# Other whole blocks, later pooling and another order of the splits in a pooled attention and quantized feed-forward kernel

## The chip, the cores and the metric

The kernel runs on one core of one Trainium2 chip. The core has TensorE (PE, matrix products into eight PSUM banks), VectorE (DVE), ScalarE (ACT), GpSimd (POOL) and SyncE (SP, whose queue issues most transfers). The metric is the time of one execution in microseconds on the device, as the median of several runs. The kernel before has a median of 1392.98 us in 3 runs (1390.27 to 1393.47).

## The reference

The input x is 16 batches of 512 rows by 512 columns. Each batch goes through a masked softmax pooling over its own rows, then through a feed-forward net with quantized weights:

```
attn_in = tanh(x @ W1 + b1)                 # 512 x 128
scores  = attn_in @ v                       # 512
p       = softmax(where(mask, scores, -1e30))   # mask: prefix, suffix or all but self
pooled  = (p @ x) / count(mask)
h       = layernorm(pooled) * gamma + beta
w1, w2  = (q - 128) * scale                 # one scale per group of 128 rows and column
y       = silu(h @ w1 + fc1_bias)           # 512 x 2048
z       = y @ w2 + fc2_bias                 # 512 x 512
out     = x + pooled + 0.5 * z
```

The precision is float32. Products are made with operands split into a high part (fp32r) and a rest: hi*hi + hi*lo + lo*hi.

## The kernel before, in words

All weights stay in SBUF. The hidden width 2048 is 16 blocks of 128, k = 0 to 15. A batch is 32 slots, numbered i, and block k's second product (fc2) stands in slots 2k and 2k+1, two of the four 128-row parts r of z in each. In each slot TensorE does, in this order: four matmuls of the first product (fc1) for two later blocks and one chunk c of the input width, then steps of the condition part of the next batches, then fc2 of block i // 2. fc1 runs five eighths of a group ahead: from slot 27 on it works for the next batch, and needs that batch's h, transposed and split (hT_hi, hT_lo), chunk by chunk.

Weights have one scale per group, and a scale's power of two is folded into the weight while its mantissa is applied to the running sum. For fc1 this is ScalarE's rescale of y_ps between chunks (L655). For fc2 the blocks in WHOLE are special: their weights are exact in the high part, so the matmul with w2_lo is left out (4 instead of 6 matmuls in a slot), and after such a block VectorE multiplies the four z banks by a ratio (rescale_z, L971). There are five whole blocks, so 20 such multiplications in a batch; the next block's fc2 on a bank waits for it. DVE runs rescale_z for block k in its slots 2k+1 and 2k+2.

The hidden value of a block goes PE (fc1) to ACT (silu, y_f, L649), ACT (y_hi, L566), DVE (y_lo, L962) and PE (fc2, L1208 waits for it). y_hi and y_lo have two buffers each, so y_hi of block k waits until fc2 of block k - 2 is done. In the code this is y_hi_part and split_y, and the lists of slots in `ffn` of each engine say where they stand.

The condition part is spread over the slots by hand-written tables, one per engine (PE_PLAN, ACT_PLAN, DVE_PLAN; a negative slot is one of the batch before; batch 1's steps run 4 slots later). Their names: TURN and XT transpose and split the columns of x, AT projects them, TANH and SC give the scores, SCAN, COLS, ROWMAX and ARGS on DVE make the exponents' arguments (L829 to L864), EXP the exponentials, PC and U split them, USUM and DSUM the sums, XS n splits row block n of x (L815 and L816), PZ n pools row block n (L1138 to L1143), which ACT writes to scratch (L627) and POOL adds to x (residual, L491), LN n takes its moments (L898), RSTD the inverse deviation (L902 to L913), and H normalises (L918). All DVE instructions stand in one queue in program order; an instruction that waits holds up all behind it.

From batch 2 on h is then turned by transfers: move_h on SP issues 16 of them (L440, scratch to h_cols) once H is done, DVE transposes 32 by 32 squares (TURNH, L925, four), ACT applies gamma and beta (AFFINE, L639), and DVE splits (SPLITH, L935 and L937). SP also issues the loads of x by columns for the batch after (L374, 16 transfers into x_cols), once the pooling has used the x splits that share their memory: eight ahead of move_h and eight behind it.

While batch 0 runs, the remaining weights are made (DVE_LATE and ACT_LATE: D1, D2 and L2 on DVE, W2 on ACT), in pieces given by UNITS1 and UNITS2.

Of the kernel before, what the change touches and what calls it, by code (L numbers as in the profile page):

```python
# [18 lines left out]
def build(nc, x, itok, cond_w, cond_b, cond_v, gamma, beta, fc1_q, fc1_s, fc1_b, fc2_q, fc2_s, fc2_b, out):  # L19
# [3 lines left out]
    ND = D // P  # L23
    NF = F // P
    UNITS1 = ((0, 2), (2, 3), (3, 4), (4, 6), (6, 8), (8, 10), (10, 12), (12, 16))
    UNITS2 = ((0, 1), (1, 2), (2, 3), (3, 4), (4, 6), (6, 8), (8, 9), (9, 11), (11, 12), (12, 16))
    WHOLE = (0, 1, 3, 9, 10)
    EARLY = 3
    SEGMENTS = ((2, 3, 3), (4, 9, 9))
    NZ = NJ * len(WHOLE)  # L30
# [13 lines left out]
    with ExitStack() as ctx:  # L44
# [128 lines left out]
        def bank(name):  # L173
# [95 lines left out]
        PE_TURN = {24: [("TH", 0), ("TH", 1)], 25: [("TH", 2)], 26: [("TH", 3)]}  # L269
# [15 lines left out]

        DVE_LATE = {0: [("D2", 2), ("D1", 4)], 1: [("D2", 3)], 3: [("L2", 2), ("D2", 4)], 4: [("D1", 6)], 6: [("L2", 4)],
                    7: [("D1", 8)], 8: [("D2", 6)], 10: [("L2", 6)], 11: [("D1", 10)], 12: [("D2", 8)], 14: [("L2", 8)],
                    15: [("D2", 9), ("D1", 12)], 18: [("D2", 11)], 19: [("D2", 12)], 20: [("L2", 11)], 22: [("L2", 12)]}
        ACT_LATE = {1: [("W2", 2)], 4: [("W2", 4)], 9: [("W2", 6)], 13: [("W2", 8)], 19: [("W2", 11)], 20: [("W2", 12)]}

# [69 lines left out]
        def _(sp):  # L360
# [197 lines left out]
        def _(act):  # L558
# [111 lines left out]
            def ffn(b):  # L670
                for i in range(SLOTS):
                    ahead, k, c = fc1_slot(i)
                    if not (ahead and is_last(b)):
                        for t in (k, k + 1):
                            if c < ND - 1:
                                rescale(b + ahead, t, c)
                            else:
                                silu(b + ahead, t)
                        if c == ND - 1:
                            y_hi_part(b + ahead, k)  # L680
                    if i % 4 == 0:
                        y_hi_part(b, i // 2 + 1)
                    for ahead, name, n in cond_steps(b, i, ACT_PLAN, ACT_TURN, ACT_MOVED):
# [35 lines left out]
        def _(dve):  # L719
# [578 lines left out]
```

## Time and profile before

| | |
|---|---|
| median of 3 runs | 1392.98 us |
| profiled execution, own time | 1393.47 us |
| its span | 1391.7 us |
| PE busy | 1305.3 us (94%), 5923 matmuls |
| DVE busy | 1032.2 us (74%), 1999 instructions |
| ACT busy | 1022.9 us (74%), 1661 instructions |
| POOL busy | 199.1 us (14%), 164 instructions |
| mean granted TensorE clock | 0.991 |
| largest queue of transfers | 24.7% of 16 engines |

The profile is of one execution. Busy time is the union of an engine's instructions. Matmuls overlap, so the distance between the starts of two of them tells more than the 0.39 us that each is shown with. Where an instruction has waited, the timeline adds the idle time of its engine and what ended it. The granted clock is 1.00 at 2.4 GHz and 0.50 at 1.2 GHz.

### The profile page before, as it was taken

The page shows a single profiled execution, that of the slowest core. Times are in us where ns is not written, and L with a number is a line of the kernel's source. Part 1 is how long each engine was busy: PE and PEld are TensorE (multiplying, and loading weights), DVE is VectorE, ACT ScalarE, POOL GpSimd, SP SyncE. Part 2 cuts the span into 40 slices and gives each one's busy share as a digit, 9 for nine tenths or more (in the row PEclk, how much of TensorE's full clock was granted, in tenths as well). Part 3 has the DMA queues.
Part 4 walks back from the last instruction along what each step waited for, and adds up shares of the span by engine and source line. Part 5 has one row for each costly group of instructions (what it writes and reads, how often), then busy time and mean ns, then how long its engine had stood idle before and what let it go on. Part 6 is the DMA issues. An engine that isn't in the chain of part 4 may idle for free.

```text
span 1391.7 us, 20257 instructions
## 1 busy us (share of the span) xinstructions
PE 1305.3 (94%) x5923; PEld 1011.3 (73%) x5923; DVE 1032.2 (74%) x1999; ACT 1022.9 (74%) x1661; POOL 199.1 (14%) x164
## 2 busy tenths in 40 slices
PE   7887999999999999999999999999999999999998
PEld 5665777677776768777676777768777677776787
DVE  6899776868768686777868768686877868768643
ACT  3675777777777777777777777777777777777775
POOL 4005011030200203011030201203011030201200
PEclk9999999999999999999999999999999999999999
DMA  7841103131140312303131140312213131140100
GB/s 245 236 151 31 61 16 61 46 61 61 22 102 1 61 61 42 82 16 61 46 61 63 24 99 1 62 62 44 79 16 70 39 61 61 26 97 1 31 31 31
DMA packets 272987, 84.28 MB, mean 61 GB/s; under 512 B 248778, under 2 KB 249444, under 8 KB 272356
## 3 DMA queue, kind: packets, MB, share of 16 engines
q1 hardware_dynamic: 272208, 82.70, 24.7%
q8 instruction: 64, 1.05, 0.3%
q14 instruction: 55, 0.45, 0.1%
q10 hardware_dynamic: 660, 0.08, 0.0%
HBM read 51.21 MB, written 16.85 MB: 49 GB/s over the span
## 4 chain that ended last, share of the span: by engine, by line
PE 50%; DVE 27%; SPq 10%; issue 6%; ACT 4%; DMA 3%; ACTq 0%; DVEq 0%
SPq L440 10%; PE z_ps L1208 10%; PE z_ps L1211 9%; PE y_ps L1179 8%; PE z_ps L1210 8%; PE y_ps L1180 8%; DVE z_ps L971 4%; DVE y_lo L962 3%; DVE scratch L918 2%; DMA h_cols<-scratch 2%; DVE h_rows L925 2%; ACT y_hi L566 2%; DVE scratch L837 1%; DVE scratch L838 1%; ACT y_ps L655 1%
## 5 line engine op out<-in xcount | busy, mean ns | idle before, releaser
L655 ACT ACTIVATE y_ps<-y_ps,ratio 128x512 f32<-128x512 f32 x768 | 474.8, 657 | 200.8 <-PE y_ps L1180 196.6
L1208 PE MATMUL z_ps<-w_hi,y_hi 128*128 128x512 f32 x1024 | 420.1, 410 | 64.3 <-DVE y_lo L962 33.3
L1179 PE MATMUL y_ps<-hT_hi,w 128*128 128x512 f32 x1016 | 399.6, 393 | 2.3 <-ACT y_ps L655 1.2
L1211 PE MATMUL z_ps<-w_hi,y_lo 128*128 128x512 f32 x1024 | 400.5, 391 | 0.0
L1180 PE MATMUL y_ps<-hT_lo,w 128*128 128x512 f32 x1016 | 397.0, 391 | 0.0
L962 DVE TENSOR_TENSOR y_lo<-y_f,y_hi 128x512 fp32r<-128x512 f32 x256 | 177.7, 694 | 173.4 <-ACT y_hi L566 173.4
L1208 PEld LDWEIGHTS z_ps<-w_hi,y_hi 128*128 128x128 f32 x1024 | 192.5, 188 | 154.7 <-DVE y_lo L962 49.2
L1210 PE MATMUL z_ps<-w_lo,y_hi 128*128 128x512 f32 x704 | 275.6, 391 | 0.0
L649 ACT ACTIVATE y_f<-y_ps,vec_cols,mant 128x512 f32<-128x512 f32 x256 | 188.4, 776 | 111.0 <-PE y_ps L1180 88.2
L1179 PEld LDWEIGHTS y_ps<-hT_hi,w 128*128 128x128 f32 x1016 | 191.4, 188 | 52.3 <-ACT y_ps L655 6.1
L1211 PEld LDWEIGHTS z_ps<-w_hi,y_lo 128*128 128x128 f32 x1024 | 192.9, 188 | 42.9 <-issue 3.6
L1180 PEld LDWEIGHTS y_ps<-hT_lo,w 128*128 128x128 f32 x1016 | 191.5, 188 | 38.8
L491 POOL TENSOR_TENSOR x<-x,scratch 128x512 f32<-128x512 f32 x64 | 87.9, 1378 | 903.7 <-ACT scratch L627 903.7
L566 ACT ACTIVATE y_hi<-y_f 128x512 fp32r<-128x512 f32 x256 | 160.7, 628 | 1.3 <-PE z_ps L1211 1.3
L1210 PEld LDWEIGHTS z_ps<-w_lo,y_hi 128*128 128x128 f32 x704 | 133.1, 189 | 24.5
L499 POOL TENSOR_TENSOR x<-x,b2h 128x512 f32<-128x512 f32 x64 | 97.4, 1551 | 180.9 <-DVE scratch L918 103.1
L971 DVE TENSOR_TENSOR z_ps<-z_ps,z_ratio 128x512 f32<-128x512 f32 x192 | 122.4, 690 | 1.2 <-DVE columns L826 0.3
L925 DVE STREAM_TRANSPOSE h_rows<-h_cols 128x512 f32<-128x512 f32 x56 | 34.9, 680 | 66.8 <-DMA h_cols<-scratch 66.8
L971 DVE TENSOR_TENSOR z_ps<-z_ps,e 128x512 f32<-128x512 f32 x128 | 79.7, 689 | 0.0
L816 DVE TENSOR_TENSOR xs_lo<-x,xs_hi 128x512 fp32r<-128x512 f32 x60 | 68.6, 1143 | 2.1
L898 DVE BATCH_NORM_STATS2 stats<-scratch 128x6 f32<-128x512 f32 x64 | 43.9, 686 | 29.3 <-ACT scratch L627 29.3
L627 ACT ACTIVATE scratch<-a_ps,columns 128x512 f32<-128x512 f32 x64 | 44.0, 688 | 8.2 <-DVE columns L890 3.5
(209 smaller groups left out, 1174.3 us busy)
## 6 DMA issues: line engine op xcount, KB each, us to landing
x<-in_x_dram SPq DMA_DIRECT2D x64, 256.0 KB, 3.4
out_dram<-x SPq DMA_DIRECT2D x64, 256.0 KB, 2.4
x_cols<-in_x_dram SPq DMA_DIRECT2D x240, 64.0 KB, 2.1
h_cols<-scratch SPq DMA_DIRECT2D x224, 64.0 KB, 2.1
fc_codes<-in_L_ffn_fc_q_dram SPq DMA_DIRECT2D x8, 1024.0 KB, 12.9
fc_scaled<-units_dram SPq DMA_DIRECT2D x4, 1024.0 KB, 17.3
e<-powers_dram SPq DMA_DIRECT2D x3, 1024.0 KB, 15.4
h_rows<-powers_dram SPq DMA_DIRECT2D x1, 1024.0 KB, 11.6
```

Of the source, the lines that this page charges most:

```text
L440: sp.dma_start(h_cols[piece, :, i * Q:(i + 1) * Q], rows[i * Q:(i + 1) * Q, :, piece]).then_inc(h_moved, 16)
L499: nc.gpsimd.tensor_tensor(xt[p][:, J, :], xt[p][:, J, :], b2h[:], ALU.add).then_inc(bias_added, 1)
L566: return nc.scalar.activation(o, i, ACT.Copy)
L649: nc.scalar.activation(y_f[k % 2][:], y_ps[k % 2][:], ACT.Silu, bias=b1[:, k:k + 1], scale=mant[:, (ND - 1) * NF + k:(ND - 1) * NF + k + 1 ...
L655: nc.scalar.activation(y_ps[k % 2][:], y_ps[k % 2][:], ACT.Copy, scale=ratio[:, c * NF + k:c * NF + k + 1]).then_inc(scaled, 1)
L962: v.tensor_tensor(y_lo[k % 2][:], y_f[k % 2][:], f32(y_hi[k % 2][:]), ALU.subtract).then_inc(split_done, 1)
L971: v.tensor_tensor(z_ps[r][:], z_ps[r][:], z_ratios[WHOLE.index(k)], ALU.mult).then_inc(z_scaled, 1)
L1179: mm(o, w, hT_hi[:, c, :], start=(c == 0), stop=False, skip_group_check=True)
L1180: last = mm(o, w, hT_lo[:, c, :], start=False, stop=True, skip_group_check=True)
L1208: mm(z_ps[r][:], y_hi[k % 2][:, rows], w2_hi[:, k, :], start=(k == 0), stop=False, skip_group_check=True)
L1210: mm(z_ps[r][:], y_hi[k % 2][:, rows], w2_lo[:, k, :], start=False, stop=False, skip_group_check=True)
L1211: last = mm(z_ps[r][:], y_lo[k % 2][:, rows], w2_hi[:, k, :], start=False, stop=(k == NF - 1 or k in WHOLE), skip_group_check=True)
```

## The change

Seven things change together. (1) The whole blocks are 1, 6, 7, 10 and 11 and no longer 0, 1, 3, 9 and 10, and the pieces of weights and the segments of scales go with them. (2) PZ 0 to 3 stand one slot later on PE and ACT. (3) DVE's XS, LN, RSTD and H move: XS 0 from slot 8 to 7, XS 1 from 9 to 11, XS 2 from 13 to 14, XS 3 from 14 to 15, LN one slot later, RSTD from 17 to 18 and H from 17 to 19. (4) The second y_hi of a group stands first in its ACT slot. (5) Its y_lo stands on DVE one slot earlier, after the rescalings and no longer ahead of them. (6) SP issues all 16 loads of x by columns ahead of move_h. (7) Block 0, no longer whole, gets its low part before batch 0 starts.

```diff
-    UNITS2 = ((0, 1), (1, 2), (2, 3), (3, 4), (4, 6), (6, 8), (8, 9), (9, 11), (11, 12), (12, 16))
-    WHOLE = (0, 1, 3, 9, 10)
+    UNITS2 = ((0, 1), (1, 2), (2, 4), (4, 6), (6, 8), (8, 10), (10, 12), (12, 16))
+    WHOLE = (1, 6, 7, 10, 11)
-    SEGMENTS = ((2, 3, 3), (4, 9, 9))
+    SEGMENTS = ((0, 1, 1), (2, 6, 6), (8, 10, 10))
...
         DVE_PLAN = {...
-                    11: [("U", 0)], 12: [("DSUM", 0)], 13: [("XS", 2), ("LN", 0)], 14: [("XS", 3), ("LN", 1)],
-                    15: [("LN", 2)], 16: [("LN", 3)], 17: [("RSTD", 0), ("H", 0)]}
+                    11: [("U", 0), ("XS", 1)], 12: [("DSUM", 0)], 14: [("LN", 0), ("XS", 2)],
+                    15: [("LN", 1), ("XS", 3)], 16: [("LN", 2)], 17: [("LN", 3)], 18: [("RSTD", 0)], 19: [("H", 0)]}
...
             def turn(b, p):
                 sp.wait_ge(xs_used, (b + 1) * NJ)
-                load_columns(b + 1, range(2))
+                load_columns(b + 1)
                 if not by_pe(b):
                     move_h(b)
-                load_columns(b + 1, range(2, ND))
...
             def ffn(b):                      # ACT
                 for i in range(SLOTS):
                     ahead, k, c = fc1_slot(i)
+                    if i % 4 == 0:
+                        y_hi_part(b, i // 2 + 1)
                     if not (ahead and is_last(b)):
...
                         if c == ND - 1:
                             y_hi_part(b + ahead, k)
-                    if i % 4 == 0:
-                        y_hi_part(b, i // 2 + 1)
...
             y_hi_part(0, 0)
+            w2_hi_part(0)
...
                     if i % 4 == 3 and i < SLOTS - 1:      # DVE
                         split_y(b, (i + 1) // 2)
-                    if i % 4 == 1:
-                        split_y(b, i // 2 + 1)
                     if (i - 1) // 2 in WHOLE:
                         for r in (2 * ((i - 1) % 2), 2 * ((i - 1) % 2) + 1):
                             rescale_z(b, (i - 1) // 2, r)
+                    if i % 4 == 0:
+                        split_y(b, i // 2 + 1)
...
             split_y(0, 0)
+            w2_lo_part(0)
             ffn(0, 0)
```

What DVE has in a row in batch 2, around the row maxima (L856 to L859), ahead of fc2 of block 4 in slot 8. Before:

```order
L852 TENSOR_TENSOR columns<-columns 128x4
L962 TENSOR_TENSOR y_lo<-y_f,y_hi 128x512
L856 TENSOR_TENSOR scratch<-scratch 128x512
L857 TENSOR_SCALAR scratch<-scratch,cur 128x512
L858 SCALAR_TENSOR_TENSOR scratch<-scratch,cur 128x512
L859 SCALAR_TENSOR_TENSOR scratch<-scratch,cur 128x512
L862 TENSOR_TENSOR scratch<-pen_p,scratch 128x512
L864 TENSOR_TENSOR scratch<-columns,scratch 128x512
L962 TENSOR_TENSOR y_lo<-y_f,y_hi 128x512
L971 TENSOR_TENSOR z_ps<-z_ps,z_ratio 128x512 x4
L815 CAST xs_hi<-x 128x512
L816 TENSOR_TENSOR xs_lo<-x,xs_hi 128x512
```

And now:

```order
L852 TENSOR_TENSOR columns<-columns 128x4
L856 TENSOR_TENSOR scratch<-scratch 128x512
L857 TENSOR_SCALAR scratch<-scratch,cur 128x512
L858 SCALAR_TENSOR_TENSOR scratch<-scratch,cur 128x512
L859 SCALAR_TENSOR_TENSOR scratch<-scratch,cur 128x512
L862 TENSOR_TENSOR scratch<-pen_p,scratch 128x512
L864 TENSOR_TENSOR scratch<-columns,scratch 128x512
L962 TENSOR_TENSOR y_lo<-y_f,y_hi 128x512
L815 CAST xs_hi<-x 128x512
L816 TENSOR_TENSOR xs_lo<-x,xs_hi 128x512
```

The first y_lo (block 3) has moved ahead of the column maxima, and the four rescalings of block 3 behind the second y_lo (block 4) are gone.

DVE in the same batch around the last two x splits, XS 2 and XS 3, and the moments LN (BN_STATS). Before:

```order
L962 TENSOR_TENSOR y_lo<-y_f,y_hi 128x512
L815 CAST xs_hi<-x 128x512
L816 TENSOR_TENSOR xs_lo<-x,xs_hi 128x512
L898 BN_STATS stats<-scratch 128x6
L815 CAST xs_hi<-x 128x512
L816 TENSOR_TENSOR xs_lo<-x,xs_hi 128x512
L898 BN_STATS stats<-scratch 128x6
L962 TENSOR_TENSOR y_lo<-y_f,y_hi 128x512
L898 BN_STATS stats<-scratch 128x6 x2
L962 TENSOR_TENSOR y_lo<-y_f,y_hi 128x512
```

And now:

```order
L971 TENSOR_TENSOR z_ps<-z_ps,z_ratio 128x512 x4
L898 BN_STATS stats<-scratch 128x6
L815 CAST xs_hi<-x 128x512
L816 TENSOR_TENSOR xs_lo<-x,xs_hi 128x512
L962 TENSOR_TENSOR y_lo<-y_f,y_hi 128x512
L971 TENSOR_TENSOR z_ps<-z_ps,z_ratio 128x512 x2
L898 BN_STATS stats<-scratch 128x6
L815 CAST xs_hi<-x 128x512
L816 TENSOR_TENSOR xs_lo<-x,xs_hi 128x512
L971 TENSOR_TENSOR z_ps<-z_ps,z_ratio 128x512 x2
L962 TENSOR_TENSOR y_lo<-y_f,y_hi 128x512
L898 BN_STATS stats<-scratch 128x6 x2
```

Eight rescalings (blocks 6 and 7) now stand among them, and each moment is ahead of its split. The splits are one slot later.

DVE from the last y_lo ahead of TURNH to the splits of h. Before:

```order
L962 TENSOR_TENSOR y_lo<-y_f,y_hi 128x512
L925 STREAM_TRANSPOSE h_rows<-h_cols 128x512 x4
L962 TENSOR_TENSOR y_lo<-y_f,y_hi 128x512
L935 CAST hT_hi<-h_rows 128x512
L937 TENSOR_TENSOR hT_lo<-h_rows,hT_hi 128x512
L962 TENSOR_TENSOR y_lo<-y_f,y_hi 128x512
L935 CAST hT_hi<-h_rows 128x512
L937 TENSOR_TENSOR hT_lo<-h_rows,hT_hi 128x512
L935 CAST hT_hi<-h_rows 128x512
L937 TENSOR_TENSOR hT_lo<-h_rows,hT_hi 128x512
L804 STREAM_TRANSPOSE scratch<-x_cols 128x512 x2
L962 TENSOR_TENSOR y_lo<-y_f,y_hi 128x512
```

And now:

```order
L962 TENSOR_TENSOR y_lo<-y_f,y_hi 128x512
L925 STREAM_TRANSPOSE h_rows<-h_cols 128x512 x4
L935 CAST hT_hi<-h_rows 128x512
L937 TENSOR_TENSOR hT_lo<-h_rows,hT_hi 128x512
L962 TENSOR_TENSOR y_lo<-y_f,y_hi 128x512
L935 CAST hT_hi<-h_rows 128x512
L937 TENSOR_TENSOR hT_lo<-h_rows,hT_hi 128x512
L962 TENSOR_TENSOR y_lo<-y_f,y_hi 128x512
L935 CAST hT_hi<-h_rows 128x512
L937 TENSOR_TENSOR hT_lo<-h_rows,hT_hi 128x512
L804 STREAM_TRANSPOSE scratch<-x_cols 128x512 x2
```

The first y_lo now stands for block 13 and no longer 12; block 13's stood behind the transposes, and block 15's is now ahead of the split of chunk 2.

## Rows read from the trace of the kernel before

**Rows 1.** Waits: engine, waiting line, releaser; total us, times, longest.

```profile
PEld z_ps L1208 <- DVE y_lo L962: 49.2, 31, 2.7
PEld z_ps L1208 <- DVE z_ps L971: 46.9, 56, 7.4
PEld a_ps L1089 <- DVE u_rows L809: 10.1, 16, 1.1
```

**Rows 2.** Timeline of PE: start, duration, instruction, idle before and releaser.

```profile
659.30 0.39 PE L1179 MATMUL y_ps<-hT_hi,w 128*128 128x512 f32 x1
...
681.73 0.50 PE L1208 MATMUL z_ps<-w_hi,y_hi 128*128 128x512 f32 x1 [1.31 <-DVE z_ps L971]
...
742.38 0.49 PE L1179 MATMUL y_ps<-hT_hi,w 128*128 128x512 f32 x1
```

**Rows 3.** Timeline of DVE, batch 7, slots 3 to 8.

```profile
667.42 0.69 DVE L962 TENSOR_TENSOR y_lo<-y_f,y_hi 128x512 fp32r<-128x512 f32 x1 [0.44 <-ACT y_hi L566]
...
680.38 0.68 DVE L962 TENSOR_TENSOR y_lo<-y_f,y_hi 128x512 fp32r<-128x512 f32 x1
```

**Rows 4.** Timelines of DVE and POOL, batch 7, x splits beside residuals.

```profile
683.82 0.69 DVE L816 TENSOR_TENSOR xs_lo<-x,xs_hi 128x512 fp32r<-128x512 f32 x1
...
695.22 1.55 POOL L491 TENSOR_TENSOR x<-x,scratch 128x512 f32<-128x512 f32 x1 [59.61 <-ACT scratch L627]
...
695.66 1.66 DVE L816 TENSOR_TENSOR xs_lo<-x,xs_hi 128x512 fp32r<-128x512 f32 x1
```

**Rows 5.** Timelines of PE, ACT, DVE, SP, batch 7, from PZ 3 to slot 27; last row batch 8.

```profile
702.57 0.39 PE L1138 MATMUL a_ps<-xs_hi,part_hi 128*128 128x512 f32 x1
...
703.58 4.96 SPq L374 DMA_DIRECT2D x_cols<-in_x_dram  x8
...
703.67 0.69 ACT L627 ACTIVATE scratch<-a_ps,columns 128x512 f32<-128x512 f32 x1
...
709.37 0.39 PE L1179 MATMUL y_ps<-hT_hi,w 128*128 128x512 f32 x1
...
710.77 1.92 DVE L918 TENSOR_SCALAR scratch<-scratch,mv,columns 128x512 f32<-128x512 f32 x4
...
711.36 0.63 ACT L566 ACTIVATE y_hi<-y_f 128x512 fp32r<-128x512 f32 x1
...
712.71 10.70 SPq L440 DMA_DIRECT2D h_cols<-scratch  x16
...
724.89 2.49 DVE L925 STREAM_TRANSPOSE h_rows<-h_cols 128x512 f32<-128x512 f32 x4 [4.63 <-DMA h_cols<-scratch]
...
727.87 0.42 DVE L935 CAST hT_hi<-h_rows 128x512 fp32r<-128x512 f32 x1
...
728.01 0.50 PE L1208 MATMUL z_ps<-w_hi,y_hi 128*128 128x512 f32 x1 [0.95 <-DVE y_lo L962]
...
728.32 0.69 DVE L937 TENSOR_TENSOR hT_lo<-h_rows,hT_hi 128x512 fp32r<-128x512 f32 x1
...
729.50 0.39 PE L1179 MATMUL y_ps<-hT_hi,w 128*128 128x512 f32 x1
729.73 0.39 PE L1180 MATMUL y_ps<-hT_lo,w 128*128 128x512 f32 x1
...
787.38 4.05 SPq L374 DMA_DIRECT2D x_cols<-in_x_dram  x8
```

The row of numbers in the next group is a window: its length, busy us (instructions) of PE, PEld, DVE, ACT and POOL, the granted clock, DMA share and GB/s.

**Rows 6.** Timeline of PE and one window, batch 1, slot 26.

```profile
226.48 0.50 PE L1208 MATMUL z_ps<-w_hi,y_hi 128*128 128x512 f32 x1 [2.12 <-DVE y_lo L962]
...
227.00:229.00 2.00, 2.00 (x6) 1.53 (x6) 1.35 (x3) 1.80 (x3) 0.00 (x0) 0.56 0.25 42
...
228.59 0.63 PE L1179 MATMUL y_ps<-hT_hi,w 128*128 128x512 f32 x1
229.02 0.63 PE L1180 MATMUL y_ps<-hT_lo,w 128*128 128x512 f32 x1
```

**Rows 7.** Timeline of PE, batch 0, slot 23.

```profile
132.13 0.80 PE L1208 MATMUL z_ps<-w_hi,y_hi 128*128 128x512 f32 x1 [6.99 <-DVE z_ps L971]
```

More of the change, by code:

```diff
@@ L258, in build @@
         PE_PLAN = {-2: [("AT", 0)], -1: [("AT", 1)], 0: [("AT", 2)], 1: [("AT", 3)], 2: [("SC", 0)],
-                   9: [("USUM", 0), ("U", 0)], 11: [("DSUM", 0)], 12: [("PZ", 0)], 13: [("PZ", 1)], 14: [("PZ", 2)],
-                   15: [("PZ", 3)]}
+                   9: [("USUM", 0), ("U", 0)], 11: [("DSUM", 0)], 13: [("PZ", 0)], 14: [("PZ", 1)], 15: [("PZ", 2)],
+                   16: [("PZ", 3)]}
         ACT_PLAN = {-4: [("XT", 0)], -3: [("XT", 1)], -1: [("XT", 2)], 0: [("XT", 3)], 1: [("TANH", 0)], 2: [("SC", 0)],
-                    7: [("EXPE", 0), ("EXP", 0)], 8: [("EXP", 1)], 9: [("EXP", 2)], 10: [("U", 0)], 12: [("PZ", 0)],
-                    13: [("PZ", 1)], 14: [("PZ", 2)], 15: [("PZ", 3)]}
+                    7: [("EXPE", 0), ("EXP", 0)], 8: [("EXP", 1)], 9: [("EXP", 2)], 10: [("U", 0)], 13: [("PZ", 0)],
+                    14: [("PZ", 1)], 15: [("PZ", 2)], 16: [("PZ", 3)]}
         DVE_PLAN = {-4: [("TURN", 0), ("TURN", 1)], -3: [("XT", 0), ("TURN", 2)], -2: [("XT", 1), ("TURN", 3)],
                     -1: [("XT", 2)], 0: [("XT", 3)], 1: [("PAR", 0)], 3: [("SCAN", 0)], 4: [("COLS", 0)],
[3 rows of a table removed]
+                    5: [("ROWMAX", 0)], 6: [("ARGS", 0)], 7: [("XS", 0)], 10: [("PC", 0), ("USUM", 0)],
+                    11: [("U", 0), ("XS", 1)], 12: [("DSUM", 0)], 14: [("LN", 0), ("XS", 2)],
+                    15: [("LN", 1), ("XS", 3)], 16: [("LN", 2)], 17: [("LN", 3)], 18: [("RSTD", 0)], 19: [("H", 0)]}
         PE_TURN = {24: [("TH", 0), ("TH", 1)], 25: [("TH", 2)], 26: [("TH", 3)]}
@@ L283, in build @@
                      ("LN", 0), ("LN", 1), ("LN", 2), ("LN", 3), ("RSTD", 0), ("H", 0), ("D1", 0), ("D1", 2), ("D1", 3)]
[L286 to L289, printed above, removed]
+        DVE_LATE = {0: [("D1", 4)], 1: [("D2", 2)], 3: [("L2", 2)], 4: [("D2", 4)], 5: [("D1", 6)], 6: [("L2", 4)],
+                    8: [("D2", 6)], 9: [("D1", 8)], 12: [("D2", 8)], 13: [("D1", 10)], 14: [("L2", 8)],
+                    16: [("D2", 10)], 17: [("D1", 12)], 19: [("D2", 12)], 22: [("L2", 12)]}
+        ACT_LATE = {2: [("W2", 2)], 5: [("W2", 4)], 13: [("W2", 8)], 20: [("W2", 12)]}
         def by_pe(a):
@@ L368, in _, with load_columns @@
             x_split = x.rearrange("b (i q) d -> b q i d", q=Q)
-            def load_columns(a, parts):
-                for s in parts:
+            def load_columns(a):
+                for s in range(ND):
                     for j in range(P // Q):
@@ L420, in _ @@
             sp.wait_ge(xs_used, NJ)
-            load_columns(1, range(ND))
+            load_columns(1)
             for g in range(2, ND):
```

1 row of the table DVE_PLAN is left out of this document.

## The prediction, made before the changed kernel ran

> **What bounds the kernel now.** I read the page's busy shares first, then the waits, then the timeline of TensorE with its stalls, then VectorE's timeline ahead of each stall. TensorE has 94% and VectorE and ScalarE 74% each, so TensorE's stalls are what can be won. The waits name nearly one releaser: the weight load L1208, first of a z_ps pair, waits for VectorE's y_lo (L962) and for VectorE's rescaling of z_ps (L971) [rows 1]. The batch period is steady, and batch 7 stands for the 14 from 1 to 14: 742.38 - 659.30 = 83.08 us from its first matmul to the next batch's [rows 2]. Matmuls of 512 columns start about 0.227 us apart when nothing waits (0.23 in [rows 5]). Of the stalls three are large: slot 8 (1.31 us idle), slot 26 (0.95), and one before y_lo(3) in slot 6, each with some 0.2 us of restart [rows 2, 5].
>
> I call y_lo(k) the split of hidden block k, and k stands in slots 2k and 2k+1. In slots 3 to 8 VectorE never rests: from the start of y_lo(2) at 667.42 it does rescalings, scans, column maxima, y_lo(3), row maxima, arguments, y_lo(4), and then the rescaling of k = 3, whose first part lets TensorE go on at 681.73 [rows 2, 3]. In slot 26 TensorE waits for y_lo(13), queued behind the four transposes of h (L925), which wait for the h_cols transfers [rows 5].
>
> **The change, part by part.** Both versions issue the same number of matmuls and of rescalings (5 whole blocks of 16), so the sum is one of places. I cut batch 7 into five stretches.
>
> *Slot 0 to y_lo(2)*, now 667.42 - 659.30 = 8.12 us [rows 2, 3]. Block 0 is no longer whole: four more matmuls, 4 x 0.227 = 0.91 us, nothing covers them. The x split u_rows now comes before TensorE needs it, as no rescaling and no longer wait stands ahead of it; that gives back some 0.47 us (10.1 us of waits in 16 cases [rows 1], not all of which TensorE loses). New: 8.56.
>
> *y_lo(2) to fc2 of block 4 (slot 8)*, now 681.73 - 667.42 = 14.31. VectorE works through, so only its list counts. The list keeps all but the rescaling of block 3; y_lo(3) only moves ahead of the column maxima, so slot 6 is free of its stall but the chain is no shorter. The end is y_lo(4), 680.38 + 0.68 + 0.06 for the signal = 681.12 [rows 3]. New: 13.70. Block 3's added matmuls (0.91) lie under VectorE's work.
>
> *Slot 8 to PZ(3)*, now 702.57 - 681.73 = 20.84 [rows 2, 5]. PZ moves one slot back: plus a slot of ten matmuls, 2.27; blocks 6 and 7 become whole: minus 8 matmuls, 1.82. That gives 21.29. But x split 3 (XS 3) now runs directly ahead of PZ(3), after y_lo(8), two rescalings and a moment step. By the same durations its cast starts near +20.2 and its xs_lo near +20.65 after slot 8, while GpSimd's residual of block 2 starts at about +20.4, since PZ(2) ends only at +19.7, 1.1 after its start, and ScalarE copies it for 0.69, until +20.4 [rows 5]. Exactly this meeting is in the trace: xs_lo takes 0.69 alone and 1.66 us when a GpSimd op has begun just before it [rows 4]. So xs_lo ends at +22.3 and PZ(3) starts at +22.35. Bounds: 21.4 if they miss each other, 22.9 if the cast has to wait too. I take 22.35, whose row is the nearest.
>
> The Trainium skill, GPSIMD Engine Reference, section 1 (Specifications), says that GpSimd's SBUF interfaces are shared with VectorE, with contention for instructions with two SBUF inputs or in a two-port mode. The xs_lo rows agree for two inputs (1.66 against 0.69). By that rule the cast would be held too when it begins after GpSimd; this would put PZ(3) at +22.9 and the sum some 7 us higher. The sum does not rest on it.
>
> *PZ(3) to slot 27*, now 729.50 - 702.57 = 26.93 [rows 5]. TensorE's own work shrinks: one slot less, and block 9 normal but 10 and 11 whole; 102 matmuls of 0.227 make 23.2 us. What comes late is h. The four normalisations (L918) now stand behind y_lo(10). Its y_hi ended at 711.36 + 0.63 = 711.99, 2.62 after slot 18 began (709.37) [rows 5]; slot 18 now begins 4.65 after PZ(3), so y_hi is ready at 7.28, y_lo at 7.93, h at 7.93 + 1.92 = 9.85. (Before: 712.71 - 702.57 = 10.14.) The queue of SyncE now has 16 x_cols transfers ahead of h_cols, not 8: it starts at 703.58 - 702.57 = 1.01, and at 0.51 us each (4.05 us for eight in batch 8) it is done by 9.1, or at 10.9 with the 0.62 of batch 7 (4.96 for eight) [rows 5]. I take 9.1, hidden. From the first h_cols issue to the first transpose are 724.89 - 712.71 = 12.18, the transposes 2.49, the split of h chunk 0 728.32 + 0.69 - 727.87 (the transposes and a y_lo end there) = 1.14, signal 0.1: 9.85 + 12.18 + 2.49 + 1.14 + 0.1 = 25.75. The stall in slot 26 is gone, as y_lo(13) is now ahead of the transposes; late next is h itself, and TensorE stands in slot 27 for 25.75 - 23.3 = 2.4 us. Below that it can't go unless h is ready earlier.
>
> *Slot 27 to the next batch*, now 12.88. The split of h chunk 2 now stands behind y_lo(15), which waits for y_hi(15); that makes slot 29 wait some 0.5 us. New: 13.4, bounds 12.9 and 13.9.
>
> Sum: 8.56 + 13.70 + 22.35 + 25.75 + 13.4 = 83.76 against 83.08, +0.68 us a batch, 14 batches (1 to 14): +9.5 us.
>
> **TensorE's clock.** In batch 1 the trace has a stall of just this size, 2.12 us idle before 226.48, and behind it the granted clock is 0.56 over 227 to 229 [rows 6]. That is the lower level, 1.2 GHz, for a time; its matmuls start 0.43 apart and not 0.227, which costs 1.7 us. The stalls of 0.95 to 1.3 us never did this. The new stall in slot 27 is 2.3 us idle in each of 14 batches. Since one case says nothing about how often, I bound it by 0 and 14 and take 6; 1.3 us each, as 0.4 of the loss lies under the wait of slot 29: +7.8 us.
>
> **Start and batch 0.** Block 0's low part is made before the first fc2: one more ScalarE copy and VectorE subtraction ahead of it, +0.6. Batch 0 has a stall of 6.99 us before slot 23 [rows 7] and smaller ones in slots 9 to 11. Those shrink by about 3 us, since no rescaling of block 3 and no L2 of blocks 6, 7 lies among the maxima. The large one doesn't go: h no longer blocks the rescaling, but TensorE waits in slot 24 for h, whose chain ends about as late. I take -3 (between -9 and +3).
>
> Total: 1391.7 + 9.5 + 7.8 + 0.6 - 3 = 1406.6 us of span. The profiled run took 1393.47, 1.8 more than its span, and the median is 0.5 under it: 1406.6 + 1.8 - 0.5 = 1408 us.
>
> **Rivals.**
> 1. *The two costs stay away: faster.* XS 3 and GpSimd miss each other (PZ(3) at +21.4: -0.95 x 14 = -13) and the clock stays at 2.4 GHz (-7.8): 1387. For it: the meeting hangs on 0.25 us. Against: it happens in every batch of the trace, and an earlier PZ(3) does not shorten the stall of slot 27. 16%.
> 2. *The clock falls in every batch*: 8 more x 1.3 = +10: 1418. For it: [rows 6]; against: only one case. 22%.
> 3. *SyncE's queue becomes the bound.* The 16 x_cols issues end at 10.9 after PZ(3), 1.1 after h is ready: +15, 1423. For it: batch 7's pace [rows 5]. 10%. It decides once an issue takes over 0.55 us.
> 4. *All cancels*: the clock hardly falls and the costs are a third smaller: 1389 to 1397. 14%.
> The forecast itself, 1400 to 1414: 38%.
>
> This measurement tells about 0.3% (4 us) from no change. Faster 0.16, same 0.16, slower 0.68. The range, 1389 to 1426, takes in rival 4, 2 and most of 3 and leaves out the far ends of 1 and 3.
>
> **What would show it.** In the new profile: no stall before L1208 in slots 6 and 26; one of about 1.3 in slot 8, now put down to y_lo; xs_lo of 1.66 us ahead of PZ(3) and a stall of the L1138 there; a stall of about 2.3 us at L1179 in slot 27, put down to the split of h, in every batch from 1 to 14; a granted clock below 0.99 over the span. I am wrong if slot 27 has no stall (h earlier than I think), or if the period is below 83.0.

## The result

The changed kernel took 1432.06 us (1429.35 to 1432.92, 3 runs) against 1392.98 (1390.27 to 1393.47): 1.0282 times as long, 95% interval 1.0252 to 1.0311. Slower was forecast, but 1408 us and at most 1426. The profiled execution has a span of 1429.9 us (before 1391.7), at a mean granted clock of 0.975 (before 0.991). Behind the changed lines TensorE's line numbers are one higher than in the rows of before, ScalarE's and GpSimd's one lower. In kernels that split the loads again, lines behind that edit are one higher once more.

Waits of TensorE, total us, times, longest: first two rows of the kernel before, then those of the changed one.

```profile
PE z_ps L1208 <- DVE y_lo L962: 33.3, 29, 2.2
PE z_ps L1208 <- DVE z_ps L971: 31.0, 31, 7.0
...
PE y_ps L1180 <- DVE hT_lo L937: 42.5, 23, 3.2
PE z_ps L1209 <- DVE y_lo L962: 16.8, 14, 1.2
PE a_ps L1139 <- DVE xs_lo L816: 15.0, 15, 1.0
PE z_ps L1209 <- DVE z_ps L971: 4.2, 14, 0.6
PE a_ps L1159 <- DVE scratch L918: 9.9, 1, 9.9
```

The matmul's waits at a z_ps pair, whose weight loads led the list before [rows 1], have shrunk from 33.3 to 16.8 us and from 31.0 to 4.2. New are one for the split of h (L937, slot 27), two and a half times the next largest, and one for the x split (L816, slot 16). Timelines of the changed kernel in batch 5, which begins at 498.44: TensorE, VectorE, GpSimd, SyncE's queue, and one window (its length, busy us of PE, PEld, DVE, ACT, POOL, granted clock, DMA share, GB/s).

```profile
498.44 0.39 PE L1180 MATMUL y_ps<-hT_hi,w 128*128 128x512 f32 x1
520.76 0.50 PE L1209 MATMUL z_ps<-w_hi,y_hi 128*128 128x512 f32 x1 [1.19 <-DVE y_lo L962]
541.24 1.33 POOL L490 TENSOR_TENSOR x<-x,scratch 128x512 f32<-128x512 f32 x1 [0.91 <-ACT scratch L626]
541.47 1.66 DVE L816 TENSOR_TENSOR xs_lo<-x,xs_hi 128x512 fp32r<-128x512 f32 x1
543.27 0.47 PE L1139 MATMUL a_ps<-xs_hi,part_hi 128*128 128x512 f32 x1 [1.02 <-DVE xs_lo L816]
544.38 9.40 SPq L374 DMA_DIRECT2D x_cols<-in_x_dram  x16
551.23 1.91 DVE L918 TENSOR_SCALAR scratch<-scratch,mv,columns 128x512 f32<-128x512 f32 x4
553.90 10.77 SPq L440 DMA_DIRECT2D h_cols<-scratch  x16
566.15 2.49 DVE L925 STREAM_TRANSPOSE h_rows<-h_cols 128x512 f32<-128x512 f32 x4 [3.73 <-DMA h_cols<-scratch]
569.82 0.77 PE L1180 MATMUL y_ps<-hT_hi,w 128*128 128x512 f32 x1 [3.13 <-DVE hT_lo L937]
...
571.50:573.50 2.00, 2.00 (x6) 1.52 (x6) 0.00 (x0) 1.60 (x3) 0.00 (x0) 0.50 0.00 0
572.10 0.63 PE L1211 MATMUL z_ps<-w_lo,y_hi 128*128 128x512 f32 x1
572.52 0.63 PE L1212 MATMUL z_ps<-w_hi,y_lo 128*128 128x512 f32 x1
```

Read down: slot 8 still waits, now for y_lo(4) (before for the rescaling, [rows 2]). The x split runs beside GpSimd and takes 1.66 us, as in [rows 4], now with TensorE waiting. The last of the four normalisations ends at 551.23 + 1.91 = 553.14, but SyncE issues x_cols until 544.38 + 9.40 = 553.78, and the move of h begins only then. TensorE stands idle 3.13 us, and from its first matmul on the clock is at its lower level (0.50: 1.2 GHz), the matmuls 0.42 apart instead of 0.227.

I cut batches 1 to 14 into the five stretches of the prediction. "Clean" is a batch without time at the lower clock: batch 7 before [rows 2, 5], batch 2 after.

| stretch | before, b 7 | predicted | after, clean | after, mean of 14 |
|---|---|---|---|---|
| slot 0 to y_lo(2) | 8.12 | 8.56 | 8.69 | 8.72 |
| to slot 8 | 14.31 | 13.70 | 13.71 | 13.73 |
| to PZ(3) | 20.84 | 22.35 | 22.52 | 22.51 |
| to slot 27 | 26.93 | 25.75 | 25.83 | 26.23 |
| to the next batch | 12.88 | 13.4 | 13.53 | 14.83 |
| sum | 83.08 | 83.76 | 84.28 | 86.02 |

The span is 38.2 us longer: 36.3 in the 14 batches (their mean was 83.42 before), 1.8 ahead of batch 1, 0.1 behind. Of the 36.3, the last stretch's 14.83 - 13.53, times 14, is 18.2: the lower clock, which [rows 6] had shown once; after, 10 of the 14 batches have such time. The stretch ahead of it is late by (26.23 - 25.85) x 14 = 5.3 (25.85 is the mean of the batches 2, 4, 12 and 14, where the queue held h up least), and the rest, 12.8, is the clean period.

### The profile page after: what moved, and what is told of

It is laid out like the page before. It is cut to its first block, busy times and chain, and to the rows that moved or that the text cites. A ratio compares the mean times of both kernels' runs of the same rounds, so it can differ in the third digit from the quotient of the medians.

```text
span 1429.9 us, 20224 instructions
## 1 busy us (share of the span) xinstructions
PE 1318.4 (92%) x5923; PEld 1028.9 (72%) x5923; DVE 1030.5 (72%) x1996; ACT 1019.7 (71%) x1660; POOL 187.6 (13%) x165
## 2 busy tenths in 40 slices
DMA packets 272987, 84.28 MB, mean 59 GB/s; under 512 B 248778, under 2 KB 249444, under 8 KB 272356
## 4 chain that ended last, share of the span: by engine, by line
PE 45%; DVE 29%; SPq 13%; issue 7%; ACT 3%; DMA 3%; ACTq 0%; DVEq 0%
SPq L440 9%; PE z_ps L1209 8%; PE y_ps L1180 8%; PE z_ps L1212 7%; PE y_ps L1181 7%; PE z_ps L1211 6%; DVE z_ps L971 5%; SPq L374 4%; DVE y_lo L962 3%; DVE xs_lo L816 2%; DMA h_cols<-scratch 2%; DVE h_rows L925 2%; ACT y_hi L565 1%; DVE stats L898 1%; DVE scratch L837 1%
## 5 line engine op out<-in xcount | busy, mean ns | idle before, releaser
L1180 PE MATMUL y_ps<-hT_hi,w 128*128 128x512 f32 x1016 | 407.1, 401 | 49.3 <-DVE hT_lo L937 42.5
L1209 PE MATMUL z_ps<-w_hi,y_hi 128*128 128x512 f32 x1024 | 417.1, 407 | 21.2 <-DVE y_lo L962 16.8
L1181 PE MATMUL y_ps<-hT_lo,w 128*128 128x512 f32 x1016 | 402.8, 396 | 0.0
L962 DVE TENSOR_TENSOR y_lo<-y_f,y_hi 128x512 fp32r<-128x512 f32 x256 | 186.9, 730 | 256.8 <-ACT y_hi L565 256.8
L1211 PE MATMUL z_ps<-w_lo,y_hi 128*128 128x512 f32 x704 | 279.4, 397 | 0.0
L1209 PEld LDWEIGHTS z_ps<-w_hi,y_hi 128*128 128x128 f32 x1024 | 196.1, 191 | 93.1 <-DVE y_lo L962 22.7
L648 ACT ACTIVATE y_f<-y_ps,vec_cols,mant 128x512 f32<-128x512 f32 x256 | 185.0, 774 | 91.6 <-PE y_ps L1181 90.7
L490 POOL TENSOR_TENSOR x<-x,scratch 128x512 f32<-128x512 f32 x64 | 83.1, 1302 | 950.8 <-ACT scratch L626 950.7
L498 POOL TENSOR_TENSOR x<-x,b2h 128x512 f32<-128x512 f32 x64 | 90.8, 1449 | 180.9 <-DVE scratch L918 103.2
L638 ACT ACTIVATE h_rows<-h_rows,vec_cols 128x512 f32<-128x512 f32 x56 | 45.2, 808 | 37.4 <-DVE h_rows L925 37.4
L816 DVE TENSOR_TENSOR xs_lo<-x,xs_hi 128x512 fp32r<-128x512 f32 x60 | 55.1, 918 | 2.1
## 6 DMA issues: line engine op xcount, KB each, us to landing
fc_scaled<-units_dram SPq DMA_DIRECT2D x4, 1024.0 KB, 16.8
```

The costliest lines, as they stand in the source:

```text
L498: nc.gpsimd.tensor_tensor(xt[p][:, J, :], xt[p][:, J, :], b2h[:], ALU.add).then_inc(bias_added, 1)
L648: nc.scalar.activation(y_f[k % 2][:], y_ps[k % 2][:], ACT.Silu, bias=b1[:, k:k + 1], scale=mant[:, (ND - 1) * NF + k:(ND - 1) * NF + k + 1 ...
L962: v.tensor_tensor(y_lo[k % 2][:], y_f[k % 2][:], f32(y_hi[k % 2][:]), ALU.subtract).then_inc(split_done, 1)
L1180: mm(o, w, hT_hi[:, c, :], start=(c == 0), stop=False, skip_group_check=True)
L1181: last = mm(o, w, hT_lo[:, c, :], start=False, stop=True, skip_group_check=True)
L1209: mm(z_ps[r][:], y_hi[k % 2][:, rows], w2_hi[:, k, :], start=(k == 0), stop=False, skip_group_check=True)
```

## The experiments

Sorted by what they tell; each was timed beside the kernel before, whose median was 1392.7 to 1393.7 us in the three groups. "Half clock" is the time in batches 1 to 14 in which the granted clock stood at 1.2 GHz, "T" the time from the start of batch 1 to that of batch 15.

| kernel | us | ratio to before (95%) | T | half clock |
|---|---|---|---|---|
| before | 1392.98 | 1 | 1167.9 | 3.4 |
| changed | 1432.06 | 1.0282 (1.0252 to 1.0311) | 1204.3 | 47.8 |
| split_alone | 1419.73 | 1.0193 (1.0176 to 1.0210) | 1193.8 | 30.7 |
| h_early_alone | 1424.61 | 1.0234 (1.0217 to 1.0251) | 1197.0 | 34.1 |
| h_early_split_loads | 1380.16 | 0.9900 (0.9879 to 0.9922) | 1156.0 | 0 |
| xs_ahead_of_ln | 1409.71 | 1.0125 (1.0108 to 1.0142) | 1179.4 | 37.5 |
| xs_h_early_split | 1370.18 | 0.9836 (0.9819 to 0.9852) | 1144.8 | 0 |
| fill_stall | 1431.02 | 1.0260 (1.0235 to 1.0285) | 1205.3 | 6.8 |
| fill_small | 1442.04 | 1.0363 (1.0326 to 1.0400) | 1214.2 | 34.1 |
| y_order_alone | 1401.72 | 1.0055 (1.0039 to 1.0070) | 1172.7 | 27.3 |
| units_alone | 1399.74 | 1.0047 (1.0031 to 1.0064) | 1171.9 | 27.3 |
| old_tables | 1383.81 | 0.9928 (0.9909 to 0.9947) | 1156.5 | 10.2 |
| old_tables_h16_split | 1384.01 | 0.9941 (0.9924 to 0.9957) | 1155.5 | 10.2 |

### What makes h late: its place, the queue, or both

h_early_split_loads, first both edits together:

```
-  ... 17: [("LN", 3)], 18: [("RSTD", 0)], 19: [("H", 0)]}
+  ... 17: [("LN", 3)], 18: [("RSTD", 0), ("H", 0)]}
...
-                load_columns(b + 1)
+                load_columns(b + 1, range(2))
                 if not by_pe(b):
                     move_h(b)
+                load_columns(b + 1, range(2, ND))
```

> The changed kernel with H in slot 18, ahead of y_lo(10), and the column loads eight ahead of the h transfers and eight behind, as before. Theory 1 (the stall of slot 27 is h's lateness, and h waits for y_lo(10) only): h is ready 7.9 after PZ(3) instead of 9.85, slot 27 waits 0.5 us, the clock stays at 0.99: 14 x 1.9 + 21 = 48 us less than the changed kernel, about 1384 us (1376 to 1395). Theory 2 (the transfers or the DVE queue behind them set slot 27): above 1415.

Measured 1380.16, 52 us under the changed kernel. Batch 5 of it begins at 486.39:

```profile
532.33 5.03 SPq L374 DMA_DIRECT2D x_cols<-in_x_dram  x8
537.03 1.92 DVE L919 TENSOR_SCALAR scratch<-scratch,mv,columns 128x512 f32<-128x512 f32 x4
538.98 10.70 SPq L440 DMA_DIRECT2D h_cols<-scratch  x16
551.16 2.49 DVE L926 STREAM_TRANSPOSE h_rows<-h_cols 128x512 f32<-128x512 f32 x4 [0.76 <-DMA h_cols<-scratch]
554.84 0.47 PE L1181 MATMUL y_ps<-hT_hi,w 128*128 128x512 f32 x1 [0.16 <-DVE hT_lo L938]
```

The queue is free when h is ready (538.95), the move starts at once (538.98), and slot 27 waits 0.16 us in place of 3.13. No batch has time at the lower clock.

h_early_alone is the first edit alone, split_alone the second:

> The changed kernel with RSTD and H of the next batch in slot 18 (ahead of that slot's y_lo) and the 16 loads of x_cols still in one piece. Theory: two things hold the move of h, H itself (its last instruction ends 54.7 us into the batch) and the loads in one piece, whose last is issued by SP at 54.1 to 55.4. With H alone earlier (ready at about 52.6) the move starts when the loads are out, 0.1 to 0.7 us earlier than now: stall of slot 27 about 2 us instead of 2.4, clock spells stay, 1424 (1415 to 1432). Rival, that SP's loads are no limit: the move starts 2.1 us earlier, the stall of slot 27 goes, the clock stays up, 1384 as with both edits.

> The changed kernel with SP's 16 loads of x_cols put back as 8 ahead of the move of h and 8 behind it; H stays in slot 19. Theory: H ends at 54.7 us into a batch and the loads in one piece end at 54.1 to 55.4, so the split frees only 0 to 0.7 us in some batches: 1428 (1422 to 1432). Rival (SP's queue is what made the change slow): the stall of slot 27 and the clock spells go, 1385 to 1390.

Measured 1424.61, as expected, and 1419.73, 2 us below my range. The gains of the two alone are 7.5 and 12.3 us, together 52. h ready at 54.7 us into the batch and a queue free at 54.1 to 55.4 are a maximum of two: with either moved the other still holds. h_early_alone holds a comparison of its own, since the last move of h has no loads ahead of it. Its batches 13 and 14:

```profile
1233.29 9.49 SPq L374 DMA_DIRECT2D x_cols<-in_x_dram  x16
1238.01 1.92 DVE L918 TENSOR_SCALAR scratch<-scratch,mv,columns 128x512 f32<-128x512 f32 x4
1242.91 10.72 SPq L440 DMA_DIRECT2D h_cols<-scratch  x16
...
1323.28 1.92 DVE L918 TENSOR_SCALAR scratch<-scratch,mv,columns 128x512 f32<-128x512 f32 x4
1325.22 10.70 SPq L440 DMA_DIRECT2D h_cols<-scratch  x16
```

In batch 13 h is ready at 1239.93 and moved from 1242.91, 2.98 later; in batch 14 at 1325.20 and 1325.22. The stretch to slot 27 is 26.59 in the one and 23.62 in the other. So I had sized the change's two delays as one cost hidden under the other; most of it was hidden, but only while h itself was late.

The traces also show where the longer issue times lie. In batches 1 to 13 of the seven kernels with undivided loads these 16 took 8.3 to 8.75 us in 51 cases and 8.8 to 10.0 in 40. In each of the 40 a 16 KB packet of the profile's queue q8, "instruction", begins 2.3 us or more before the issue of the last load ends; of the 51 only two have one, in their last 0.4 us. For the loads of batch 5 above, the window 544.38 to 553.78 has (packets, MB, share of 16 engines):

```profile
q8 instruction: 1, 0.02, 0.8%
```

In the changed kernel this packet meets the loads in the odd batches from 3 on. That it is what slows them was not tested.

### What the lower clock costs

fill_stall fills the wait of slot 27 with work that nobody uses:

```
+            def fill(b):
+                pe.wait_ge(pooled_done, (b + 1) * NJ + NJ)
+                for _ in range(10):
+                    mm(a_ps[0][:], wc_hi[:, 0, :], wc_hi[:].rearrange("p c a -> p (c a)"), start=True, stop=True)
...
+                    if i == 27 and not is_first(b) and not is_last(b):
+                        fill(b)
```

> The changed kernel with ten extra 128x512 matmuls on TensorE at the head of slot 27 of batches 1 to 14, ahead of the wait for h; their result goes to a free PSUM bank and is not used. They last 10 x 0.227 = 2.3 us and so fill the stall of 2.4 us without moving anything. Theory 1 (the idle stall makes the granted clock fall, and that is some 21 of the 39 us lost): about 1411 us (1405 to 1416), granted clock back at 0.99, batch periods all near 84.4. Theory 2 (the longer stretches behind slot 27 are themselves a wait for ScalarE or VectorE, and the clock only falls along with them): 1428 to 1436 us, periods of 86 to 88 stay.

Measured 1431.02: the clock came back (half clock 47.8 to 6.8 us), the time did not. Neither theory foresaw that. Its rows in batch 5 (start 500.11) and at the start of batch 6, and one of its waits:

```profile
568.21 2.43 PE L1223 MATMUL a_ps<-wc_hi 128*128 128x512 f32 x10
572.12 0.47 PE L1180 MATMUL y_ps<-hT_hi,w 128*128 128x512 f32 x1 [1.48 <-DVE hT_lo L937]
586.22 0.49 PE L1180 MATMUL y_ps<-hT_hi,w 128*128 128x512 f32 x1 [0.44 <-issue]
589.11 0.50 PE L1209 MATMUL z_ps<-w_hi,y_hi 128*128 128x512 f32 x1 [1.01 <-issue]
...
PE z_ps L1209 <- issue: 5.6, 5, 1.3
```

Two costs were added. At the start of batches 4, 6, 8, 10 and 12, where the kernel's loop over pairs of batches jumps back, TensorE waits 1.0 to 1.3 us for its own issue, that is for nothing that the profile shows; the waits of the changed kernel have no such row for L1209. And h comes about 1 us later in the odd batches from 3 on, where the packet of the queue "instruction" now falls beside the last transfers of h and not beside the loads: the last one lands 3.3 to 4.0 us after its issue, in the changed kernel 2.1. The Trainium skill (Runtime: NRT & Kernel Launch, Instruction fetch mechanics) says that a taken branch breaks the sequential prefetch and can stall the engine on a fetch. By that page a wait on issue belongs at the first instructions behind a loop's jump, and this trace agrees: all five lie there.

fill_small has the same instructions with a quarter of the columns, to part the price of the instructions from that of the clock:

```
-                    mm(a_ps[0][:], wc_hi[:, 0, :], wc_hi[:].rearrange("p c a -> p (c a)"), start=True, stop=True)
+                    mm(a_ps[0][:, 0:P], wc_hi[:, 0, :], wc_hi[:, 0, :], start=True, stop=True)
```

> The changed kernel with ten unused matmuls of 128x128 at the head of slot 27, where fill_stall had ten of 128x512: the same number of instructions on TensorE, about a quarter of the work (some 0.6 us of a stall of 2.4). Theory: what fill_stall won by the clock it lost to its own twenty instructions a batch, which move the fetches of instructions (TensorE waits 1.0 to 1.3 us on issue at the start of every pass of the loop, and a fetch runs beside the last transfers of h in odd batches). These costs, about 16 us in all, are here too, and the clock falls as in the changed kernel: 1445 (1438 to 1450). Rival: the instructions cost nothing and the clock is not what the changed kernel loses by: 1432 with spells as there.

Measured 1442.04, near the 1445 expected, with 34.1 us of half clock. Both costs of the twenty instructions are there again: the first stretch is 9.24 us on average (fill_stall 9.21, changed 8.72), the fourth 26.84 (26.88, 26.23), together some 16 us. The fillers have the same number of instructions, and 27.3 us less of half clock are worth 14.41 - 13.76 in the last stretch, 9 us over 14 batches, of 11.0 us between the medians. That is a third of a microsecond for each at the lower clock, and the same third gives 47.8 x 0.33 = 16 for the changed kernel. Against fill_stall the changed kernel has 41 us more of half clock and a last stretch longer by 14.83 - 13.76, 15 us over 14 batches, which is 0.37 for each and gives 18, as the stretches said. So the clock's price there is 16 to 18 us, not the 7.8 forecast.

### The x split beside GpSimd

xs_ahead_of_ln:

```
-  ... 14: [("LN", 0), ("XS", 2)], 15: [("LN", 1), ("XS", 3)], ...
+  ... 14: [("XS", 2), ("LN", 0)], 15: [("XS", 3), ("LN", 1)], ...
```

> The changed kernel with XS(2) ahead of LN(0) in slot 14 and XS(3) ahead of LN(1) in slot 15. Theory: TensorE waits 1.02 us in slot 16 for xs_lo of XS(3), because LN(1) stands ahead of it and the xs_lo instruction takes 1.66 us beside GpSimd; with XS first that wait goes and all behind it, the loads and H too, comes 1.0 to 1.3 us earlier: 1416 (1410 to 1422), with the clock spells as they are. Rival, DVE's order does not matter since LN only moves behind: XS(3) is earlier but H is no earlier, the wait is given back in slot 27: 1430.

Measured 1409.71, just below the range. With the moment step behind it, xs_lo misses GpSimd's residual and takes 0.69 again; the wait of slot 16 is gone and PZ(3) comes 1.19 us earlier (21.32 after slot 8, not 22.51) in each batch, 17 of the 25 us by which T is shorter. The rest is in the last two stretches: 10 us less of half clock, and h 0.2 us a batch sooner after PZ(3).

### The parts of the change in the kernel before

y_order_alone moves only y_hi and y_lo, units_alone takes only the new rescaling plan (UNITS2, WHOLE, SEGMENTS, the LATE tables) and the loads in one piece, old_tables takes both and leaves PE_PLAN, ACT_PLAN and DVE_PLAN as before.

> The kernel before with the new order of the second y_hi and y_lo of each group alone. Theory 1: y_lo(13) is ahead of the transposes of h, so the stall of slot 26 (1.2) goes; slot 6's goes too but slot 8's grows by as much; the split of h chunk 2 stands behind y_lo(15) and costs 0.4, and h itself is late by 0.3: -0.5 us a batch, about 1384 us (1377 to 1391). Theory 2 (the order of y is what makes h late): slower than 1393.

> The kernel before with only the new rescaling plan (UNITS2, WHOLE, SEGMENTS, DVE_LATE, ACT_LATE, the weights of batch 0, the loads in one piece); the tables and the places of y_hi and y_lo are those of before. Theory: TensorE's wait of 1.57 us in slot 8 for a rescaling of z goes, the waits for y_lo in slots 6 and 26 (1.4 and 1.3 us) stay; some of it comes back in slot 27, where h then is the last: 1382 (1374 to 1390). Rival: as with the new order of y alone (1401.7, against 1393 before), the wait in slot 8 only changes its name and the time is 1393; then the gain of old_tables needs both edits.

> The changed kernel with the three tables of steps (PE, ACT, DVE) as before, so that PZ, XS, LN, RSTD and H stand where they stood; whole blocks, order of y_hi and y_lo, and the column loads stay changed. Theory 1 (what costs is that PZ and H are later: h is late, TensorE idles in slot 27, the clock falls): PZ(3) comes 2.7 us earlier after slot 8, with a stall of about 1 before it, slot 27 waits 1 us or less, the clock stays, the period is 81.8 and the time about 1376 us (1360 to 1395), faster than the kernel before. Theory 2 (the new whole blocks are the cost, since their rescalings stand between the pooling steps): over 1400 us.

The first two are slower than before (1401.72, 1399.74), both together faster (1383.81), and every one is slower than I expected. Rows of y_order_alone in slot 8 of batch 5 with a window, then of units_alone in slot 26 of batch 5:

```profile
513.89 2.48 DVE L971 TENSOR_TENSOR z_ps<-z_ps,z_ratio 128x512 f32<-128x512 f32 x4
514.63 0.50 PE L1208 MATMUL z_ps<-w_hi,y_hi 128*128 128x512 f32 x1 [2.73 <-DVE z_ps L971]
516.00:519.00 3.00, 3.00 (x18) 1.55 (x20) 2.93 (x6) 1.36 (x3) 0.00 (x0) 0.50 0.00 0
```

```profile
559.82 0.71 DVE L925 STREAM_TRANSPOSE h_rows<-h_cols 128x512 f32<-128x512 f32 x1 [2.55 <-DMA h_cols<-scratch]
562.23 0.65 DVE L962 TENSOR_TENSOR y_lo<-y_f,y_hi 128x512 fp32r<-128x512 f32 x1
562.93 0.50 PE L1209 MATMUL z_ps<-w_hi,y_hi 128*128 128x512 f32 x1 [2.17 <-DVE y_lo L962]
```

In y_order_alone the wait of slot 6 is gone, but VectorE's list up to the rescaling of block 3 is as long as before: TensorE meets it in slot 8 and waits 2.7 us at once, where it had waited about 1.2 and 1.31 [rows 2]. Two waits have been joined into one, and at the joined one the clock fell in 8 of 14 batches (0.50 in the window). In units_alone slot 8 is free, TensorE reaches slot 26 earlier and waits there 2.1 to 3.4 us for a y_lo queued behind the transposes of h: again half clock in 8 of 14, those with waits of 2.56 us or more, and none at the 2.11 to 2.17 of the other six, of which batch 5 is one. Taking a third to a half of the half clock from each T, both stand at 1158 to 1164 and before at 1166 to 1167: 3 to 8 us better, and the clock takes that back. (That split is worked out, not run.) With both edits neither long wait is left in most batches (10.2 us of half clock), and the gains add.

old_tables_h16_split: H in slot 16 of old_tables, right behind LN(3), and SP's loads split.

> The changed kernel with the tables PE_PLAN, ACT_PLAN and DVE_PLAN of before (run alone: 1384), and RSTD and H in slot 16 right behind LN(3), with SP's loads split 8 and 8. Theory: with the old tables TensorE still waits 1.6 us in slot 27 for h; H comes about 1.2 us earlier, ahead of two rescalings of z, and the wait shrinks by as much in 14 batches: 1367 (1362 to 1374). Rival: the two rescalings that now stand behind H are waited for by TensorE in slot 17, and the wait only moves: 1384.

Measured 1384.01, no gain. The edit moved nothing: in all batches but the first no instruction stood between LN(3) and H on VectorE, and h was ready at 52.4 us into the batch as in old_tables. It tests neither theory, except that splitting the loads alone buys nothing where the queue is free before h.

### All that helped, together

xs_h_early_split: the edits of xs_ahead_of_ln and h_early_split_loads in the changed kernel.

> Three edits to the changed kernel at once: XS(2) and XS(3) ahead of LN(0) and LN(1) (alone: 1409.7), RSTD and H in slot 18, and SP's loads split 8 and 8 (these two: 1380.2). Theory: the first takes 1.25 us out of slot 16 in each batch, the others take the stall of slot 27 and with it the spells at half clock; nothing is shared, and since DVE waits 1.0 us for y_hi just ahead of H in the run with XS first, H comes a further 0.4 us early: 1361 (1355 to 1367). Rival: the gain of slot 16 is given back in slot 27, since h can't come earlier: 1378 or more.

Measured 1370.18, 0.9836 of before (0.9819 to 0.9852), so faster than both kernels, and 9 us above my expectation. The busy times of its profile:

```profile
PE 1296.6 (95%) x5923; PEld 1015.1 (74%) x5923; DVE 1023.3 (75%) x1996; ACT 1017.9 (74%) x1660; POOL 204.3 (15%) x165
```

and the head of slot 27 in batch 5 (start 484.96), with the normalisations ahead of it:

```profile
534.96 1.91 DVE L919 TENSOR_SCALAR scratch<-scratch,mv,columns 128x512 f32<-128x512 f32 x4
552.76 0.47 PE L1181 MATMUL y_ps<-hT_hi,w 128*128 128x512 f32 x1 [0.81 <-DVE hT_lo L938]
```

PZ(3) is 1.19 us earlier, but h only 0.65 (ready at 51.9 after the batch's start, in h_early_split_loads at 52.6), so 0.45 us a batch comes back as a wait in slot 27. My rival named this, but as all or nothing; it took 0.45 of 1.19.

## Why the prediction was right or wrong

The direction and the places of the waits were forecast; three terms of the sum were not sound: the clock's (+7.8, measured 16 to 18), the loads' 9.1 us taken as hidden (measured some 5) and the -3 of batch 0 (measured +0.4). A smaller error lies in the five stretches.

- **Five stretches.** Each is within 0.17 us of the clean batch, and the waits are where they were named: none in slots 6 and 26, about 1.2 in slot 8 for y_lo, 1.02 in slot 16 for the x split, 2.35 and more in slot 27 in each of the 14 batches. Batch 5 has h ready 9.87 us after PZ(3), forecast 9.85. The errors all have one sign and add to 0.5 us a batch; the clean change is the 12.8 us from above, forecast 9.5. Part of this nearness is luck: batch 7 was one of the shortest before (83.08, the mean is 83.42), and against the mean the same 83.76 would have been +4.8 us.
- **The x split.** The meeting with GpSimd that I took from [rows 4] came in every batch, with xs_lo at 1.66 us. The dearer case, with the cast held too, didn't occur, since the cast began 0.24 us ahead of GpSimd and took 0.43. The Trainium skill (GPSIMD Engine Reference, section 1, Specifications) names two SBUF inputs or a two-port mode as what contends with GpSimd. The traces agree for two SBUF inputs. A cast, which has one, is held as well where it begins behind GpSimd's instruction, as here in batch 4 of old_tables, 1.30 us for 0.42:

```profile
443.21 1.29 POOL L490 TENSOR_TENSOR x<-x,scratch 128x512 f32<-128x512 f32 x1 [60.58 <-ACT scratch L626]
443.48 1.30 DVE L815 CAST xs_hi<-x 128x512 fp32r<-128x512 f32 x1
```

- **SyncE's queue, "I take 9.1, hidden".** Half wrong. The 16 loads take 8.3 to 8.75 us in some batches and 9.15 to 9.5 in others (0.52 to 0.59 each). The move of h begins 0.1 to 0.85 us after h in seven batches, 3.8 us in all; the rest of the 5 us by the stretches is in the move itself, which took 11.3 to 11.5 us in batches 1, 6 and 8 and 10.7 to 10.9 in the others. split_alone, which also has less half clock, gives 12.3. And "hidden" was only true beside an h that was itself late.
- **The clock, 6 x 1.3.** The largest miss: 10 batches, in four of them twice as long as in batch 1 before, and 16 to 18 us. I had one case, a wait of 2.12 us, and took 6 of 14 between 0 and 14. I also forecast a wait of 2.3 us; it was 2.35 to 3.23, and at waits of 2.8 or more the clock fell in 8 of 9 batches, at 2.35 to 2.52 in 2 of 5. Length alone doesn't decide, as in split_alone 13 waits are 2.33 to 2.49 us and it fell at 8 of them; but none of its falls lasts twice as long, and its half clock is 30.7 us for 47.8. So the queue's lateness also feeds the clock's cost.
- **Start and batch 0.** -3 was wrong: batch 0 took 0.4 us more, the start 1.4 (forecast 0.6). The stalls of slots 9 to 11 did shrink, from 5.7 to 4.2 us, but the large one grew from 6.99 [rows 7] to 9.9, now for h (the last row of waits above). I had said that this wait doesn't go, and not asked whether it takes up what the others give.
- **The rivals.** Rival 2 (clock, in 10 of the 14 batches) and rival 3 (queue, in seven) came true in part, beside the forecast. I had priced them one by one as alternatives; they add. 9.5 + 7.8 + 0.6 - 3 = 14.9 us of span against 38.2: missing are 10.4 of clock, 5 of the queue, 3 of the clean period, 4 ahead of batch 1.

What stays open: whether the packets of the queue "instruction" are what slows the 16 loads, and why the clock falls at one wait of 2.5 us and not at another.

## What to carry to other kernels

Where a transfer starts at the later of two times (its data and a free queue), an experiment on one of them shows only the distance to the other: move both before you call either harmless. Count waits by their length, not only by their sum: two waits of 1.3 us cost 2.6, and one of 2.7 in their place costs up to 1.5 more where the clock falls at it, so an edit that takes away one wait and lets the next grow can lose. And add rivals that can hold at the same time.

## What the hardware showed that I had not expected

- In batches 1 to 14 of the thirteen traces the clock never fell at a wait of TensorE of up to 1.66 us; the shortest wait with a fall was 1.83, and 1.70 behind the small fillers. It fell at 11 of 28 waits between 1.7 and 2.3 us, at 34 of 53 up to 2.8, and at 26 of 31 above. Length alone doesn't decide: in y_order_alone waits of 2.70 to 2.83 us brought it down in 8 batches and not in 6. A microsecond at the lower clock cost 0.33 to 0.37 us behind slot 27; in y_order_alone, behind slot 8, the stretch to PZ(3) is 1.5 us longer for 3.4 us of half clock, 0.45 for each.
- Ten unused matmuls with their weight loads, beside some 370 in a batch, cost 16 us in all though they lay in a wait that was there anyway: TensorE's first stretch behind the loop's jump took 1.0 to 1.6 us longer, five times, and h came 1 us later in the odd batches from 3 on. That these are fetches of instructions fits the rows and was not tested by itself.
- All 112 two-input xs_lo splits begun 0.2 to 0.4 us after a GpSimd instruction took 1.66 us for 0.69, and 28 casts in the two old_tables kernels, begun as closely behind one, 1.2 to 1.3 for 0.42; x splits and casts begun ahead of GpSimd kept their time, and so did the moments of one input (0.69). A rescaling with one operand in PSUM beside GpSimd kept its 0.6 us a piece.
